# Moving the split of the fold blocks from GpSimd to VectorE

### Which function is being tuned?

```python
# layer 0: a picked 64x64 matrix per batch entry, then a memory FFN
h = einsum('bct,bcd->bdt', x, W0[ids0])
u = uncertainty(h)                  # holds var(h) per row, and its mean over ALL rows
x = x + h + gate(u) * (softmax(top8(...)) @ values @ Wvd.T @ Wvu.T)
# layer 1: a linear layer with a picked LoRA, then a linear layer with a spectral update
y = x @ base.T + base_bias + (x @ A[ids1].T) @ B[ids1].T
x = x + y @ (W_base + fourier_update(enc, coefs, masks)).T + b_base
```

### What does the change do?

GpSimd no longer makes the low part of the blocks 2 to 11. VectorE makes it, with the same operation and operands, right after the statistics of tile q = 2 of the block before. The last two blocks of VectorE are written out behind its loop, because the last one makes no further low part.

```diff
-        def split(b, i):
-            ready = b + 1 if isinstance(b, int) else pool.snap(b + 1)
-            pool.wait_ge(s["bhi_ready"], ready)
-            pool.tensor_tensor(blk_lo[:, i], blk_raw[:], f(blk_hi[:, i]), ALU.subtract
-                               ).then_inc(s["blo_ready"], 1)
-
         def one(b, i, last=False):
 
             row_lo(b, 1, i)
             row_lo(b, 2, i)
-            if not last:
-                split(b + 1, 1 - i)
             row_lo(b, 3, i)
             row_lo(b, 4, i)
...
         def one(b, i, lo, hi, beside=None):
             for q in range(PER):
                 var_stats(dve, spacer, g, v, tile_of(b, q), (i + q) % 2)
+                if q == 2 and (not isinstance(b, int) or b + 1 < NB):
+                    dve.wait_ge(s["bhi_ready"], b + 2)
+                    dve.tensor_tensor(blk_lo[:, 1 - i], blk_raw[:], f(blk_hi[:, 1 - i]), ALU.subtract
+                                      ).then_inc(s["blo_ready"], 1)
                 if beside is not None:
                     beside(b, q)
...
-        with dve.Fori(0, KC // 2) as j:
+        with dve.Fori(0, KC // 2 - 1) as j:
             b = j * 2 + LBLK
             one(b, 0, *m_rows(b), const_step)
             one(b + 1, 1, *m_rows(b + 1), const_step)
+        one(NB - 2, 0, *m_rows(NB - 2), const_step)
+        one(NB - 1, 1, *m_rows(NB - 1), const_step)
```

### What does the profiler show before the change?

One profiled execution on the slowest core, in us unless ns is written; L12 is line 12 of the kernel. 1 busy time (PEld: TensorE's weight loads), 2 busy tenths in 40 slices (PEclk: granted clock), 3 DMA queues, 4 the chain that ended last, 5 costly groups with the idle time before them and its releaser, 6 DMA issues.

```text
span 1622.8 us, 26450 instructions
## 1 busy us (share of the span) xinstructions
PE 1591.4 (98%) x7690; PEld 1318.0 (81%) x7690; DVE 718.0 (44%) x2506; ACT 587.3 (36%) x1269; POOL 397.4 (24%) x219
## 2 busy tenths in 40 slices
PE   7899999999999999999999999999999999999998
PEld 3577778788888888888888888888888888888886
DVE  4555777633333333333333333333333333333333
ACT  3343333433333333333333333333333333333332
POOL 3677887211111111111111111111111111111110
PEclk9899999999999999999999999999999999999999
DMA  9576663632222222222222222232222222222221
GB/s 334 182 239 209 189 198 113 196 90 86 86 86 85 85 86 85 85 85 86 86 85 85 86 86 86 85 86 86 86 86 86 86 86 86 86 86 86 86 69 50
DMA packets 160287, 176.46 MB, mean 109 GB/s; under 512 B 104654, under 2 KB 123041, under 8 KB 160138
## 3 DMA queue, kind: packets, MB, share of 16 engines
q1 hardware_dynamic: 157058, 165.74, 33.8%
q10 hardware_dynamic: 3208, 10.48, 1.8%
HBM read 136.49 MB, written 39.32 MB: 108 GB/s over the span
## 4 chain that ended last, share of the span: by engine, by line
PE 83%; POOL 7%; issue 5%; DMA 2%; DVE 2%; ACT 1%; SPq 1%; ACTq 0%; POOLq 0%; DVEq 0%
PE pair L1255 44%; PE pair L74 7%; PE pair L75 7%; PE pair L76 7%; PE pair L1220 6%; POOL v_lo L220 6%; PE pair L1228 5%; PE pair L1194 2%; DMA v_x<-in_x 1%; PE pair L1277 1%; PE pair L1276 1%; PE pair L1284 1%; POOL blk_lo L656 1%; PE pair L1209 1%; PE pair L1199 0%
## 5 line engine op out<-in xcount | busy, mean ns | idle before, releaser
L1255 PE MATMUL pair<-m_hi,t_xt_hi 128*128 128x512 f32 x1024 | 332.1, 405 | 0.0
L1255 PE MATMUL pair<-m_lo,t_xt_hi 128*128 128x512 f32 x1024 | 322.1, 396 | 0.0
L1255 PE MATMUL pair<-m_hi,t_xt_lo 128*128 128x512 f32 x1024 | 321.8, 395 | 0.0
L1100 POOL TENSOR_TENSOR t_narrow<-t_a_raw,t_narrow 128x256 fp32r<-128x256 f32 x64 | 46.8, 731 | 1094.9 <-ACT t_xt_hi L1003 1094.9
L1255 PEld LDWEIGHTS pair<-m_hi,t_xt_lo 128*128 128x128 f32 x1024 | 192.4, 188 | 46.9
L1255 PEld LDWEIGHTS pair<-m_lo,t_xt_hi 128*128 128x128 f32 x1024 | 192.2, 188 | 45.8
L1255 PEld LDWEIGHTS pair<-m_hi,t_xt_hi 128*128 128x128 f32 x1024 | 180.2, 189 | 34.3
L74 PE MATMUL pair<-t_narrow,t_xt_hi 128*128 128x352 f32 x512 | 177.7, 347 | 0.0
L220 POOL TENSOR_TENSOR v_lo<-v_x,v_hi 128x1024 fp32r<-128x1024 f32 x64 | 160.0, 2508 | 63.2 <-ACT v_hi L214 63.2
L75 PE MATMUL pair<-t_narrow,t_xt_hi 128*128 128x352 f32 x512 | 169.5, 331 | 0.0
L76 PE MATMUL pair<-t_narrow,t_xt_lo 128*128 128x352 f32 x512 | 168.5, 329 | 0.0
(11 more groups left out here) (222 smaller groups left out, 2624.6 us busy)
## 6 DMA issues: line engine op xcount, KB each, us to landing
v_x<-in_x SPq DMA_DIRECT2D x64, 512.0 KB, 3.5
t_xt<-in_x_t SPq DMA_DIRECT2D x64, 512.0 KB, 3.3
out<-t_out_sb SPq DMA_DIRECT2D x64, 512.0 KB, 2.8
t_rhs_b<-bk_hi SPq DMA_DIRECT2D x256, 64.0 KB, 2.4
t_a_raw<-in_lora_a SPq DMA_DIRECT2D x128, 64.0 KB, 2.9
t_bd<-w_kinds SPq DMA_DIRECT2D x128, 64.0 KB, 2.3
t_rhs_c<-bk_lo SPq DMA_DIRECT2D x128, 64.0 KB, 2.2
blk_raw<-in_left_blocks ACTq DMA_DIRECT2D x10, 512.0 KB, 4.5
```

The source lines that it names most:

```text
L1100: pool.tensor_tensor(lora_groups(p, 1), b["a_raw"][:, p], f(lora_groups(p, 0)), ALU.subtract)
L1255: last = pe.matmul(pm_ps[:, c], lhs, m[:, k, c], start=a, stop=z)
```

### What were the times without the change?

| | before |
|---|---|
| median of 3 runs | 1627.33 us (1626.56 to 1627.7) |
| the profiled execution's own time | 1624.58 us |
| its span in the profile | 1622.8 us |
| PE busy | 1591.4 us (98%) |
| DVE busy | 718.0 us (44%) |
| ACT busy | 587.3 us (36%) |
| POOL busy | 397.4 us (24%) |
| chain that ended last | PE 83%, POOL 7%, issue 5%, DMA 2%, DVE 2% |
| in the chain: POOL v_lo L220, POOL blk_lo L656 | 6%, 1% |

### Faster or slower?

Change in run time: -0.34%.

The kernel after takes 1619.88 us (median of 14 runs, 1616.58 to 1624.26). The kernel before, run beside it, takes 1625.63 us over 14 runs, 1.70 us less than the 1627.33 us that the first three of them gave. The ratio is 0.9966, interval 0.9955 to 0.9976: faster by 5.75 us, the interval running from about 4 to 7 us.

The account below looks back on a forecast made before the run. The prediction took TensorE to nearly set the pace in the fold, losing time only to v_lo. From 1627.3 us it took 5 us of returned waits less 1.3 us for new meetings, giving 1623.6 us, range 1621.0 to 1628.0.

Parts of the forecast that it names:

- The 1.3 us taken off for new meetings of VectorE and GpSimd: In the fold, VectorE now comes in the middle of a v_lo and delays its own statistics: 1.3 us off the gain.
- TensorE nearly sets the pace, and its one regular loss is the wait for v_lo: In the fold, TensorE is busy 18.38 of 18.70 us; its waits for v_lo come 8 times, 5.2 us in all.
- GpSimd's low part is what v_lo comes too late for: In ten blocks, 2.41 us leave GpSimd before v_lo, which can then end at about 184.2, ahead of TensorE's need at 185.7.
- Ten blocks at about 0.5 us, 5 us: In the fold, each of ten blocks gives back about 0.5 us of TensorE's wait for v_lo, 5 us.
- ScalarE may be late with a v_hi, because it loads the next block only behind the low part: Strongest way to the other side: TensorE waits about 0.8 us in another tile per block, not 0.5; time about 1630 us.
- The two written-out blocks of VectorE give nothing: VectorE's last two blocks leave the loop; the forecast gave that nothing.

### Why was the prediction wrong?

The main cause of the 5.75 us that the kernel gained: in seven of the eight blocks of the fold's loop, TensorE came to a standstill for the low part of one tile, v_lo, and lost 0.97 us in the first of these blocks and 0.56 us in each of the other six. Two delays stood one behind the other on GpSimd just ahead of that v_lo: the low part of the next block (2.41 us), and a meeting with VectorE's operation on const_part, a running sum to which VectorE adds two products per block (where the two overlapped, v_lo took 3.38 us and not 2.40). With the low part on VectorE both are gone, since v_lo then starts ahead of the const_part product, and the period of a block falls from 18.67 to 18.12 us with TensorE busy all through. With an idle subtraction of the same size put back on GpSimd in that place, the period was 18.67 us again and the kernel took 1.0008 times the time of before.

The mechanism was foreseen; two terms of the sum 1627.3 - (5 - 1.3) = 1623.6 us failed. The 1.3 us taken off for new meetings of VectorE and GpSimd measured 0, and the time to start from was 1.70 us too high. It is the start that put the time outside the range: the measured gain of 5.75 us, taken from 1627.33 us, gives 1621.6 us, inside the stated range of 1621.0 to 1628.0.

Point by point:

- "TensorE nearly sets the pace, and its one regular loss is the wait for v_lo": right. After the change TensorE is busy 18.12 of 18.12 us.
- "GpSimd's low part is what v_lo comes too late for": right, with a condition that the prediction saw in the rows but did not use. With the low part left on GpSimd and only VectorE's first product moved by one tile, the period was also 18.12 us and the ratio 0.9964. So the low part alone fits into the slack of these blocks. That the meeting alone would fit too is an estimate: v_lo, which ended at 183.28 us after the change, would end 0.98 us later, at 184.26, and TensorE began that tile at 185.09.
- "Ten blocks at about 0.5 us, 5 us": the sum came out, the count did not, so that it fits so well is partly luck. Of the eight waits that were counted, 5.2 us in all, two are of 0.2 us on the weight load alone, in blocks where the products show no idle time. TensorE stood still for v_lo in eight of the ten blocks: the seven of the loop, and one ahead of it, which has no const_part product. There v_lo took 2.40 us, not held up, but ScalarE's v_hi before it came late behind the issue of a store (1.33 us; 0.67 in the kernel with the moved product, where TensorE's products show no idle time in this block). By the traces the gain was 0.73 us ahead of the loop (of which 0.35 also came without any change to these blocks, in the kernel with the moved product), 0.97 in the loop's first block (12.08 us from the loop's entry to the first identity product, which ends the block's sum, against 11.11 in the kernel with the moved product, both at full granted clock), and six times 0.56: at most 5.06 us in all.
- "Minus 1.3 us for new meetings of VectorE and GpSimd": this term failed, it is 0. VectorE does meet GpSimd: its low part took 1.67 to 2.94 us, where the same operation took as little as 1.21 us in the setup. But with that operation left out altogether the period was the same 18.12 us and the ratio the same 0.9966. VectorE was busy 16.66 of 18.12 us and had the room to wait.
- "ScalarE may be late with a v_hi, because it loads the next block only behind the low part": the delay came, 4.18 us of idle ScalarE in the block shown, its v_hi at 188.45 us where 188.9 was named for the low part's end. The price did not: TensorE reached that tile at 192.81 us without waiting.
- "The two written-out blocks of VectorE give nothing": right, 0.9995 (0.9986 to 1.0004) alone.
- The range, 1621.0 to 1628.0 us, missed 1619.88 us by 1.1. Of the 3.72 us between 1623.6 and 1619.88, 1.70 are the base: the kernel before had a median of 1627.33 us in three runs, 1625.63 in fourteen with these three, and 1624.17 in 21 others. The other 2.02 are the gain, 5.75 us and not 3.73, of which 1.3 is the term above. The remaining 0.7 stays open; it is less than the gain is uncertain (its interval is about 4 to 7 us).

The Trainium skill, page "SBUF — State Buffer", section "SBUF: two separate sides", says that a VectorE operation with two SBUF inputs and a GpSimd operation that reads SBUF contend for a shared port pair: the one that starts first holds it for its whole instruction, and the other one blocks fully. The traces agree: the const_part product took 1.47 us where it came first and v_lo then 3.38; where v_lo came first it took 2.40 and the product 2.45 to 3.38. They also agree in that it takes two SBUF inputs: VectorE's m_lo, with one of its inputs in PSUM, took 1.23 us (at 194.59 us of the kernel before) while GpSimd's v_lo ran (2.40 us from 193.44).

The spread of the runs goes with the granted clock, as far as their records show it. The fourteen runs of the kernel after had spans of 1622.4 us at a mean clock of 0.990 down to 1614.8 at 0.995. Against the 21 other runs of the kernel before, means at the same clock, each of one to eight runs, give 4.5 us at 0.992 (1624.3 and 1619.8), 4.7 at 0.993 (1622.9 and 1618.2), 3.8 at 0.994 (1621.7 and 1617.9), 5.2 at 0.995 and 3.7 at 0.996: mostly somewhat less than the 5.06 us of the traces and the 5.75 of the medians. Why one execution gets the better clock stays open.

### What carries over to other kernels?

When an engine waits for a chain by half a microsecond per round, list everything that runs on the chain's slow engine between two of its steps, and what another engine does to it there; removing either of two delays can give the whole gain, and moving one operation by a tile (here 0.9964) may do as well as moving work to another engine (0.9966). An operation moved to an engine with idle time is charged only for what it delays on the path: check the next consumer's slack in microseconds before taking anything off a forecast. And a forecast in absolute time rests on its base: the first three runs, within 1.2 us of each other, had a median 1.7 us above that of all fourteen.

### What did the runs show of the hardware that was not expected?

The granted clock after a wait differed between executions that had the same wait. At the entry of the fold's loop TensorE stood idle 2.31 us in the kernel before (up to 141.20 us) and 2.46 us in the kernel after (up to 140.41 us). The windows that follow show its granted clock in the last column but two.

Windows of the kernel before:

```profile
140.00:144.00 4.00, 2.80 (x12) 2.35 (x13) 1.12 (x2) 1.49 (x2) 4.00 (x3) 1.00 0.75 246
```

Windows of the kernel after:

```profile
140.00:144.00 4.00, 3.59 (x9) 2.85 (x10) 0.63 (x2) 0.63 (x1) 2.50 (x2) 0.57 0.72 253
```

The products after the change then started 0.43 us apart and not 0.23, the lower of TensorE's two levels (1.2 GHz and 2.4). It cost that execution 1.47 us (12.58 us to the next identity product, against 11.11 at full clock in the kernel with VectorE's product moved), so the profiled execution shows less than the change is worth. The idle time alone did not decide it: with VectorE's product moved, TensorE was idle 2.31 us and kept full clock, as before the change; with only the two blocks written out it was idle the same 2.31 us, up to 137.83 us, and went to the lower level a microsecond later:

```profile
138.39 0.39 PE L76 MATMUL pair<-v_hi,v_w 128*128 128x512 f32 x1
...
139.32 0.63 PE L76 MATMUL pair<-v_hi,v_w 128*128 128x512 f32 x1
139.74 0.63 PE L74 MATMUL pair<-k_hi,blk_hi 128*128 128x512 f32 x1
```
